# Code-word copies, expert-weight requests, share sets and the lag of the output adds in a gated alignment and mixture-of-experts block

## The diff under test

ScalarE copies the code words in four parts, one after each of the distance units 9 to 12, in place of one copy after the last unit. ScalarE asks for the expert weights: the first two right after the last transposed tokens are copied out, the others at the end of each expert's copies; GpSimd did so before, the last six after its waits and copies for the gate. The three share sets are written in one operation into a layout whose innermost index is the tile, so that each of 32 matmuls reads 117 neighbouring columns. The four operations that name each tile's owner come after the pads. LAG is another list: before it is min(n, 4) to n = 32, then 2, then falls to 0 at n = 72; after it is at most 1 to n = 7, 2 to n = 9, 3 to n = 32, 2 to n = 54, then 1.

```diff
-    LAG = [min(n, 4) if n < 3 * AHEAD else max(0, min(2, NSEQ - 6 - n)) for n in range(NSEQ)]
+    LAG = [min(n, 1, NSEQ - 1 - n) + (n >= 8) * (n < 5 * AHEAD) + (n >= 10) * (n < 3 * AHEAD) for n in range(NSEQ)]
...
+        def by_slot(sets):
+            flat = sets[:, IDS:IDS + PARTS, :, :].rearrange("p s j i -> p (s j i)")
+            return flat.rearrange("p (i s j) -> p i s j", s=PARTS, j=JT)
...
-            def weights(e):
-                if e >= 2:
-                    pool.wait_ge(s_wt, CH * (e - 1))
-                pool.dma_start(stage[:, e % 2, :, :], exp_v[e]).then_inc(s_w[e % 2], 16)
-
             pool.wait_ge(s_tr, CH * NG)
-            weights(0)
-            weights(1)
...
-            for e in range(2, E):
-                weights(e)
...
-            v.wait_ge(s_code, 1)
+            v.wait_ge(s_code, 4)
...
+            def own_tiles(b):
+
                 lnk(v.tensor_tensor(whose[:, :, :], spread(tiles[:, 0:1], [[1, JT], [0, E]]),
                                     spread(tend[:, 0:1], [[0, JT], [1, E]]), ALU.is_ge))
                 lnk(v.tensor_reduce(owner, whose[:, :, :], AX.X, ALU.add))
                 lnk(v.tensor_scalar(owner, owner, float(E - 1), None, ALU.min))
                 v.tensor_copy(owners[:, b, :], owner[0:1, :]).then_inc(s_own, 1)
...
-                for m in range(PARTS):
-                    ins = v.tensor_tensor(sets[:, IDS + m, :, :], sets[:, SETS - 1, :, :],
-                                          spread(pieces[:, m, 0:1], [[0, JT], [1, KT]]), ALU.mult)
-                ins.then_inc(s_shareh, 1)
+                member = sets[:, SETS - 1, 0:1, 0:1].rearrange("p j i -> p (j i)")
+                v.tensor_tensor(by_slot(sets), spread(member, [[1, KT], [0, PARTS], [KT, JT]]),
+                                spread(pieces[:, 0, 0:1], [[1, KT], [KT, PARTS], [0, JT]]),
+                                ALU.mult).then_inc(s_shareh, 1)
...
             pads(0)
+            own_tiles(0)
             cells(1, 0)
             ids(0)
...
             pads(1)
+            own_tiles(1)
...
                 if i + 1 < NG:
                     roots(i + 1)
+                else:
+                    for e in range(2):
+                        act.dma_start(stage[:, e, :, :], exp_v[e]).then_inc(s_w[e], 16)
...
+            def codes_laid(k):
+                if k == 0:
+                    act.wait_ge(s_xn, NT)
+                    act.wait_ge(s_lane, 1)
+                n0, n1 = k * (NS + 1) // 4, (k + 1) * (NS + 1) // 4
+                nc.scalar.copy(words[:, n0:n1, 0:W1 + 1], bass.AP(codes[:, :].tensor, codes[:, :].offset,
+                                                                  [codes[:, :].ap[0], [0, n1 - n0], [1, W1 + 1]])).then_inc(
+                    s_code, 1)
+
             for u in range(NG - 1, NU):
                 distances(u)
+                if u >= NG + 1 and u < NG + 5:
+                    codes_laid(u - NG - 1)
...
-            act.wait_ge(s_xn, NT)
-            act.wait_ge(s_lane, 1)
-            nc.scalar.copy(words[:, :, 0:W1 + 1], bass.AP(codes[:, :].tensor, codes[:, :].offset,
-                                                          [codes[:, :].ap[0], [0, NS + 1], [1, W1 + 1]])).then_inc(s_code, 1)
...
                     for n in range(CH):
                         expert_in(CH * c + n)
+                    if c + 2 < E:
+                        act.wait_ge(s_wt, CH * (c + 1))
+                        act.dma_start(stage[:, c % 2, :, :], exp_v[c + 2]).then_inc(s_w[c % 2], 16)
...
                 if t == TB + 6:
-                    pe.wait_ge(s_own, 2)
+                    pe.wait_ge(s_outside, 2)
...
-                                           sets[:, IDS:IDS + PARTS, :, i].rearrange("p s j -> p (s j)"),
+                                           by_slot(sets)[:, i, :, :].rearrange("p s j -> p (s j)"),
```

More of the change, by code:

```diff
@@ L1005, in place_choices @@
                 lnk(v.tensor_copy(partf[:, :, :], parts[:, :, :]))
+                lnk(v.tensor_scalar(lastt[:, :], tend[:, :], -1.0, None, ALU.add))
+                lnk(v.tensor_tensor(inlast[:, :, :], spread(partf[:, 0, 0:1], [[0, E], [TB, K]]),
+                                    spread(lastt[:, 0:1], [[1, E], [0, K]]), ALU.is_equal))
+                lnk(v.tensor_reduce(inl[:, :], inlast[:, :, :], AX.X, ALU.add))
+                v.tensor_scalar(outside[:, :], inl[:, :], -1.0, 1.0, ALU.mult, ALU.add).then_inc(s_outside, 1)
+            def own_tiles(b):
                 lnk(v.tensor_tensor(whose[:, :, :], spread(tiles[:, 0:1], [[1, JT], [0, E]]),
@@ L1011, in place_choices @@
                 v.tensor_copy(owners[:, b, :], owner[0:1, :]).then_inc(s_own, 1)
[L1013 to L1017, removed]
             def lay_lanes(b):
```

## What the kernel has to compute

```python
def reference(x, ctx, g_xattn, g_ffn, gate_w, expert_w):      # x [2, 2048, 512], ctx [2, 154, 512]
    # 1. dynamic time warping of the 154 context rows onto the 2048 normalised tokens, for each batch
    a, xn = ctx, layernorm(x)
    D = sqrt(maximum(|a|^2 + |xn|^2 - 2 a @ xn.T, 0))         # [154, 2048]
    R[i, j] = D[i, j] + min(R[i-1, j], R[i, j-1], R[i-1, j-1])
    # walk back from the last cell; every cell (i, j) of the path adds row a[i] to expanded[j]
    x = x + tanh(g_xattn) * expanded
    # 2. mixture of 8 experts, two for each token
    xf = layernorm(x)
    w, sel = top_k(xf @ gate_w.T, 2);  w = softmax(w)
    out[n] = sum over e in sel[n] of w[n, e] * (expert_w[e] @ xf[n])
    return x + tanh(g_ffn) * out
```

## The kernel as it stood

| what | value |
|---|---|
| median of 3 runs (lowest, highest) | 668.71 us (666.65, 669.94) |
| the profiled execution's own time | 667.38 us |
| its span | 665.6 us |
| busy: TensorE, VectorE, ScalarE, GpSimd | 501.6, 296.2, 245.6, 246.2 us |
| chain that ended last: TensorE, VectorE, DMA, issue | 52%, 19%, 15%, 7% |
| chain, last expert tiles: start of one to start of the next (642.58, 646.45) | 3.87 us |
| chain, expert weights landing (119.08, 133.05, 145.24) | 5.85, 8.24, 6.04 us |

### Profiler output for the unedited kernel

How to read it: one execution, slowest core, us unless ns; L and a number is a source line. 1 busy time by engine, 2 the same in 40 slices (tenths; PEclk the granted TensorE clock), 3 DMA queues, 4 the chain that set the end, 5 groups by cost and what they waited for, 6 DMA issues and landing times.

```text
span 665.6 us, 7589 instructions
## 1 busy us (share of the span) xinstructions
PE 501.6 (75%) x1994; PEld 265.1 (40%) x2006; DVE 296.2 (45%) x1522; ACT 245.6 (37%) x455; POOL 246.2 (37%) x239
## 2 busy tenths in 40 slices
PE   3899995567700000654999998899989999999994
PEld 3554334345500000323545453444444445444442
DVE  6889966985998886897773200000000000000000
ACT  3665348454510000175286712222323223223321
POOL 4003902210000000004221344667756686667752
PEclk9899997687755555685899989999999999999998
DMA  9913323690006000375565955678767787787765
GB/s 299 347 30 119 110 57 89 202 250 18 1 0 253 0 0 13 143 282 179 193 228 153 348 95 95 120 139 164 143 108 146 133 161 138 140 158 137 144 107 73
DMA packets 53547, 91.76 MB, mean 138 GB/s; under 512 B 19263, under 2 KB 19263, under 8 KB 53347
## 3 DMA queue, kind: packets, MB, share of 16 engines
q0 software_dynamic: 20736, 53.49, 38.9%
q1 hardware_dynamic: 32000, 36.93, 17.1%
q10 hardware_dynamic: 771, 0.86, 0.4%
HBM read 50.05 MB, written 41.21 MB: 137 GB/s over the span
## 4 chain that ended last, share of the span: by engine, by line
PE 52%; DVE 19%; DMA 15%; issue 7%; ACT 3%; POOL 3%; SPq 0%; ACTq 0%; POOLq 0%; DVEq 0%
PE psum L1664 29%; PE psum L1437 8%; DMA out_dram<-prow,add_ids 5%; DVE met L878 5%; PE psum L1649 4%; DMA tokens<-x_rows,gather_ids 3%; DMA stage<-in_L_ffn_expert_w_dram 3%; DVE tokens L881 3%; DVE tokens L816 2%; PE psum L1478 2%; PE psum L1413 2%; DMA out_dram<-work,add_ids 2%; DVE tokens L943 2%; POOL out_dram L649 1%; DMA am<-in_ctx_dram 1%
## 5 line engine op out<-in xcount | busy, mean ns | idle before, releaser
L1664 PE MATMUL psum<-big,tokens 128*128 x624 | 283.2, 597 | 0.0
L1664 PEld LDWEIGHTS psum<-big,tokens 128*128 128x128 f32 x624 | 113.9, 193 | 114.0 <-issue 114.0
L636 POOL DMA_INDIRECT tokens<-x_rows,gather_ids x78 | 79.4, 1018 | 65.9 <-PE psum L1649 18.3
L649 POOL DMA_INDIRECT out_dram<-work,add_ids x40 | 63.3, 1583 | 50.5 <-ACT work L1357 14.9
L649 POOL DMA_INDIRECT out_dram<-prow,add_ids x38 | 60.4, 1591 | 46.3 <-DMA out_dram<-work,add_ids 16.0
L1357 ACT ACTIVATE work<-psum,tile_shares 128x512 f32<-128x512 f32 x40 | 27.4, 686 | 108.4 <-PE psum L1664 95.6
L1649 PEld LDWEIGHTS psum<-ident,tokens 128*128 128x128 f32 x312 | 39.6, 145 | 52.1 <-issue 36.3
L1437 PE MATMUL psum<-big,aT 128*80 128x512 f32 (+1 forms) x128 | 60.3, 601 | 0.0
L1357 ACT ACTIVATE prow<-psum,tile_shares 128x512 f32<-128x512 f32 x38 | 26.0, 685 | 91.8 <-PE psum L1664 91.8
L1649 PE MATMUL psum<-ident,tokens 128*128 128x128 f32 x312 | 49.1, 282 | 12.5 <-DMA tokens<-x_rows,gather_ids 12.3
L1323 ACT ACTIVATE stage<-tokens,nm 128x512 f32<-128x512 f32 x32 | 21.5, 709 | 97.3 <-DVE tokens L943 97.3
(11 more groups left out here) (322 smaller groups left out, 648.1 us busy)
## 6 DMA issues: line engine op xcount, KB each, us to landing
tokens<-in_x_dram SPq DMA_DIRECT2D x16, 1024.0 KB, 10.7
stage<-in_L_ffn_expert_w_dram POOLq DMA_DIRECT2D x8, 1024.0 KB, 7.1
x_rows<-stage SPq DMA_DIRECT2D x32, 256.0 KB, 2.2
out_dram<-tokens POOLq DMA_DIRECT2D x4, 1024.0 KB, 5.3
out_dram<-tokens SPq DMA_DIRECT2D x4, 1024.0 KB, 9.7
tokens<-dist_rows SPq DMA_DIRECT2D x52, 64.0 KB, 2.2
dist_rows<-work SPq DMA_DIRECT2D x16, 160.0 KB, 2.0
dist_rows<-prow SPq DMA_DIRECT2D x5, 256.0 KB, 11.3
```

Of the source, the lines that this page charges most:

```text
L636: pool.indirect_dma_start(out=xin[:, n % UX, :], out_offset=None, in_=x2_d[b][:, :], in_offset=bass.IndirectOffsetOnAxis(ap=gids[:, b, j:j ...
L649: pool.indirect_dma_start(out=out_d.rearrange("b t c -> (b t) c"), in_=yout(n), in_offset=None, out_offset=bass.IndirectOffsetOnAxis(ap=ai ...
L1664: ins = nc.tensor.matmul(psum[:, UP + n % UP, :], xinT[:, n % UX, c, :], expT[:, bass.ds(own, 1), c, :].rearrange("p o d -> p (o d)"), sta ...
```

## On the chip

Run time went down by 3.1%.

The changed kernel takes 647.35 us (median of 4 runs, 646.84 to 648.09), where the kernel before, run beside it, takes 668.54: a ratio of 0.9686 with a 95% interval of 0.966 to 0.9712, or 21.2 us less. The profiled executions have spans of 645.1 and 665.6 us.

The account below looks back on a forecast made before the run. Three stretches with different limits: VectorE paces the wave stage, strided share matmuls come next, and adds holding gathers starve TensorE. 8 + 2 + 0.5 + 12 = 22.5 us off 668.7 gives 646 us, range 635 to 657.

Parts of the forecast that it names:

- The lag: GpSimd's queue at the gather of tile 11: adds 1 to 5 go out before it, add 6 behind; 12 us off.
- The wave stage: VectorE's 8.8 us wait for ScalarE's kept rows: experts done some 10 us earlier, 8 us of it reaching the end.
- The share sets: TensorE's 32 share matmuls: 6.51 us at a stride becomes about 2 with neighbouring columns; about 2 us reach the end.
- The owners: The operations naming tile owners, moved later: about half a microsecond off the end.
- The way to a slower kernel: Early adds, crowded by batch 2's stores, take some 15 us each; tile 11's gather near 405, end about 675; slower 0.03.

## Looking back

### Why the prediction was right, and where it was not

The measured fall is 21.2 us, 668.54 to 647.35. The forecast was 22.5 us, to 646, from four terms. Two causes carry the outcome. The largest is the lag list, whose first places let GpSimd issue more adds early: with the old list put back alone the kernel takes 659.97 us, 12.6 more. The second is ScalarE's earlier start on the experts in the wave stage: with the code words' copy and the weight requests both put back it takes 657.94 us, 10.6 more. The share sets are third, 4.9 us. That the sum came so close is partly luck: the share sets were priced too low, and the lag somewhat too high for what TensorE's stretch gave.

**The lag (forecast 12 us, measured 12.6 put back alone, 9.8 in the stretch that it sets).** The prediction read from GpSimd's program order that with a lag of 1 the adds 1 to 5 go out before the gather of tile 11 and that add 6 stands behind it, where before it was add 3. The trace shows just that: the add behind that gather, at 361.44, is add 6 (they count from 0), and the six ahead of it were issued from 318.35 to 352.21. Adds of one batch follow one another 5.6 to 9.5 us apart, and each holds back the gathers behind it on GpSimd; three adds less in that queue, and TensorE finds every gathered tile from the second share matmuls to the end. That stretch took 268.9 us before, 7.7 of them waits for gathered tiles, and takes 259.1 now, which is 67 tiles at 3.87 us. With the old list put back alone it takes 271.5, 2.6 more than before; there an add met VectorE's longer write of the share sets and took 5.88 us to issue in place of 1.58, which is likely why, though no run takes the two apart. With only the first ten places of the list put back the kernel takes 663.0 us, more than with the whole old list: the gentler falls later bring nothing without the early adds. The Trainium skill, DMA: Bandwidth & Descriptors, section Rules for kernel authors, says that an accumulating DMA must wait for the earlier one's semaphore when both touch the same bytes. No run here went without that wait, so what it guards against is not seen, only its price.

**The wave stage (forecast 8 us, measured 8.9 in the trace).** VectorE stood 8.8 us for rows that ScalarE keeps, because ScalarE was held up by the experts. The first fill starts at 170.08 in place of 179.00, and with both parts put back the wait is 8.3 us again. The prediction gave two reasons, the 6.19 us copy of the code words and the late weights, and priced them only together. What it did not see is that they stand in for one another. The last expert copy ends at 155.6 us before, 145.4 with the words alone put back, 145.2 with the weights alone put back and 141.5 after the change (14 us earlier, where the forecast said some 10); before, VectorE stood from 147.9 to 156.7 us, so it needs the kept rows from 147.9 on, and waits only in the first case. Put back alone the words cost 0.7 us and the weights 1.3, neither clear of noise.

**The share sets (forecast 2 us, measured 4.9 by the median, 3.8 in the span).** The step that failed is the one that let only VectorE's wait of 1.52 us behind the first pass reach the end, about 2 us, and gave VectorE's write no price. The 32 matmuls were forecast at about 2 us and take 2.22. But the write on VectorE went from 2.24 us to 6.50. The strided side was moved, not taken away (VectorE now reads the one-hot set at a step of 64 bytes, as TensorE read the share sets before): 6.51 and 2.24 us add up to 8.75 before, 2.22 and 6.50 to 8.72 after. It pays because VectorE has the time: the first write lies wholly in its wait for TensorE, the second keeps TensorE standing 3.07 us, which is less than the 4.3 us that TensorE saves. And the first pass, 4.3 us shorter, brings the alignment of batch 1 forward; with the old sets the gather of tile 11 is 2.1 us later, some 1.2 of it from that pass. The Trainium skill, SBUF — State Buffer, section Door 1: The DMA port swizzle, says that consecutive accesses run at full rate within a 16-byte line and pay for each crossing. The trace agrees: at a step of 64 bytes TensorE took 203 ns for 117 columns (6.51 us over 32 matmuls), 1.74 ns each, against 69 ns with neighbours, and VectorE now takes 1.74 ns an element (6.50 us over 3,744) where it took 0.64 (802 ns over 1,248). VectorE's write changed in more than the step (one operation for three, another order of its loops), and no run separates these.

**The owners (forecast 0.5 us).** The gather of tile 0 is 9.5 us earlier and the first fill 8.9, so some 0.6 us came between them. This part was not run by itself, so that the owners bring it is not shown.

**The way to a slower kernel.** The forecast named one: early adds of 15 us each that push the gather of tile 11 back by 35 us. They came 5.6 to 9.5 us apart, and the gather of tile 11 went out 9.6 us earlier (360.16 in place of 369.71).

The three costs put back one at a time, 12.6, 10.6 and 4.9, come to 28 us where the whole change gives 21.2. Some 2.6 us of the excess lie in the stretch where the old list meets the new share write; the kernel before has no such write, and in the changed one a tile is in hand when they meet. Part of the rest is likely the queue: with the old list GpSimd's adds pace the tiles, and an earlier start is partly given back to it. No run shows this part, so it stays open.

### What to carry to other kernels

When one engine issues both the loads of later work and dependent stores of earlier work in program order, count which stores are issued ahead of the gate where the engine stands anyway: stores brought forward into that stand cost nothing here, and those left behind hold every load after them. Two causes of one wait are not two gains: find the time at which the waiting engine meets the result, and ask which of the causes, alone, already beats it. A layout that gives one engine neighbouring reads gives another engine the stride, so price both sides and put the slow one where its engine waits, and look at what the slow one holds up on other engines.

### What the runs showed of the hardware

The operations with the 64-byte step came to the same cost on both engines, 1.74 ns an element, and those without it to 0.59 (TensorE) and 0.64 (VectorE). With the old share sets put back TensorE's strided pass took 6.51 us at a granted clock of 0.99 and again at 0.87, while its pass over neighbours took 2.22 us at 1.00 and 3.37 at 0.50 (the last with the first ten places of the lag list put back): the strided pass did not follow the clock. A GpSimd DMA issue that fell into VectorE's long write took 4.5 to 7.1 us, in place of 1 to 1.6, and ended only after the write. A megabyte of expert weights landed in 7.5 us (median) when ScalarE asked for it and in 7.1 when GpSimd did; with one part put back it was 6.2 and 6.5. So what the changed request brought was its moment, not its speed.
